# Eight exponentials, one per head and chunk, in the softmax of the first attention

**Profile.** One profiled execution on the slowest core, in us unless ns is written; L12 is line 12 of the kernel. 1 busy time (PEld: TensorE's weight loads), 2 busy tenths in 40 slices (PEclk: granted clock), 3 DMA queues, 4 the chain that ended last, 5 costly groups with the idle time before them and its releaser, 6 DMA issues. The chain is left out here.

```text
span 462.4 us, 8927 instructions
## 1 busy us (share of the span) xinstructions
PE 398.6 (86%) x3344; PEld 355.6 (77%) x3344; DVE 303.0 (66%) x582; ACT 195.0 (42%) x357; POOL 170.5 (37%) x152
## 2 busy tenths in 40 slices
PE   4798557899899989999989989997676999999992
PEld 3687547789788878978978978886653898989891
DVE  2556497759949958957966984994654456554533
ACT  4735921542543443433434253342430655545440
POOL 2101370326256075174253534614582714120301
PEclk9999967999999999999999999999795899999998
DMA  6853000001001001001000000030000000101011
GB/s 205 260 171 127 23 6 19 24 4 42 25 2 45 23 0 45 23 0 45 23 0 23 23 23 0 24 116 0 2 1 0 1 0 1 45 0 45 1 45 45
DMA packets 8517, 17.46 MB, mean 38 GB/s; under 512 B 1328, under 2 KB 2224, under 8 KB 8112
## 3 DMA queue, kind: packets, MB, share of 16 engines
q1 hardware_dynamic: 8496, 17.18, 11.4%
HBM read 15.08 MB, written 2.10 MB: 37 GB/s over the span
## 5 line engine op out<-in xcount | busy, mean ns | idle before, releaser
L1116 DVE TENSOR_TENSOR work_c<-bank,Mask 128x512 f32<-128x512 f32 x64 | 40.5, 685 | 10.0 <-PE bank L504 9.2
L970 DVE TENSOR_TENSOR hidl<-hid,hidh 128x512 fp32r<-128x512 f32 x32 | 26.8, 854 | 27.7 <-PE bank L655 14.4
L1289 POOL TENSOR_TENSOR rr<-rr,Half 128x32 f32<-128x32 f32 x8 | 44.1, 5517 | 0.6
L655 PE MATMUL bank<-W2h,hidh 128*128 128x256 f32 x128 | 36.0, 281 | 0.0
L951 ACT ACTIVATE hid<-bank,B 128x512 f32<-128x512 f32 x32 | 22.0, 688 | 33.0 <-PE bank L644 32.5
L655 PE MATMUL bank<-W2l,hidh 128*128 128x256 f32 x128 | 35.9, 280 | 0.0
L655 PE MATMUL bank<-W2h,hidl 128*128 128x256 f32 x128 | 35.8, 280 | 0.0
L1293 POOL TENSOR_TENSOR xTpl<-xTp,xTph 128x512 fp32r<-128x512 f32 x8 | 12.4, 1547 | 51.3 <-ACT xTph L687 51.2
L521 PE MATMUL bank<-work_c,work_b 128*32 128x128 f32 x512 | 27.4, 287 | 3.4 <-DVE work_c L1116 3.4
L504 PE MATMUL bank<-work_c 32*128 32x256 f32 x256 | 28.2, 408 | 0.8 <-ACT qxT L818 0.4
L521 PEld LDWEIGHTS bank<-work_c,work_b 128*32 128x32 f32 x512 | 20.3, 114 | 7.8 <-DVE work_c L1116 4.9
(11 more groups left out here) (231 smaller groups left out, 1324.9 us busy)
## 6 DMA issues: line engine op xcount, KB each, us to landing
work_c<-in_x_feat SPq DMA_DIRECT2D x8, 256.0 KB, 2.6
xTp<-in_x_feat SPq DMA_DIRECT2D x8, 256.0 KB, 2.5
xres<-in_x_tok SPq DMA_DIRECT2D x8, 256.0 KB, 2.6
cT<-in_c_feat SPq DMA_DIRECT2D x8, 256.0 KB, 2.6
W<-in_w SPq DMA_DIRECT2D x2, 1024.0 KB, 5.2
out_rows<-xo SPq DMA_DIRECT2D x4, 512.0 KB, 2.6
work_b<-in_rope SPq DMA_DIRECT2D x1, 1024.0 KB, 6.2
W<-in_wf SPq DMA_DIRECT2D x1, 256.0 KB, 2.8
```

The lines of the kernel that those rows point to most:

```text
L655: last = mm(bank[4 + t // 2][:, (t % 2) * D:(t % 2 + 1) * D], h[:, f % HR, t * P:(t + 1) * P], w[:, f, :], start=f == 0 and t % 2 == 0 and ...
L970: v.tensor_tensor(dst, src, upper.bitcast(F32), ALU.subtract).then_inc(done, 1)
L1116: v.tensor_tensor(quarters(Sb[:, n % RS, :], 4), quarters(bank[4 + n % RS][:], 4), causal_four, ALU.mult).then_inc(s_Sb, 1)
L1289: g.tensor_tensor(dst, dst, Half[:, 0:n], ALU.pow).then_inc(s_done, 1)
```

**Old kernel.**

| | before |
|---|---|
| median of 3 runs | 465.8 us (465.63 to 466.03) |
| the profiled execution | 464.52 us |
| its span | 462.4 us |
| PE busy | 398.6 us, 86% of the span |
| DVE busy | 303.0 us, 66% |
| ACT busy | 195.0 us, 42% |
| POOL busy | 170.5 us, 37% |

**Task.**

```python
logits = jnp.einsum('bhk,bhkm->bhm', q_t * scale, hk)
p = jax.nn.softmax(logits, axis=-1)
hv = hv * ge[..., :, None] + s_t[..., :, None] * v_t[..., None, :]
o_t = jnp.einsum('bhm,bhmv->bhv', p, hv)
...
o = o * jax.lax.rsqrt(jnp.mean(o * o, axis=-1, keepdims=True) + NORM_EPS) * g_norm_w
```

**Patch.** ScalarE's one exponential over 128 x 512 becomes eight over 128 x 64, each with its own column of the scaled negative maximum as bias and its sum written to a column of `Zs` by the same instruction. VectorE's subtraction of the maximum becomes a multiplication of the 128 x 8 tile of maxima by -1/32; VectorE's reduction to `Zs` goes. GpSimd squares `Zs` after the exponentials, and the next row's maxima and exponentials wait for the readers of the row before.

```diff
--- before.py
+++ after.py
@@ -177,7 +177,7 @@
     s_Sp, s_Sm = sem("S_psum"), sem("S_masked")
     s_kbTp, s_kbT = sem("kbT_psum"), sem("kbT")
     s_Lp, s_lg, s_mx, s_lc, s_pe = sem("L_psum"), sem("logits"), sem("logit_max"), sem("logits_shifted"), sem("p_exp")
-    s_Z, s_zz, s_pa, s_paTp, s_paT = sem("p_sum"), sem("p_sum_sq"), sem("p_decayed"), sem("paT_psum"), sem("paT")
+    s_zz, s_pa, s_paTp, s_paT = sem("p_sum_sq"), sem("p_decayed"), sem("paT_psum"), sem("paT")
     s_PTp, s_PT, s_Hvp, s_Hv = sem("PT_psum"), sem("PT_masked"), sem("Hv_psum"), sem("Hv")
     s_Op, s_osq, s_ms, s_rn0, s_rn, s_on = sem("O_psum"), sem("O_sq"), sem("O_ms"), sem("rn_var"), sem("rn"), sem("O_normed")
     s_onTp, s_onT, s_Yp, s_yA = sem("onT_psum"), sem("onT"), sem("Y_psum"), sem("yA")
@@ -757,7 +757,11 @@
             def a_exp(i):
                 act.wait_ge(s_lc, i + 1)
                 after(act, s_onTp, i)
-                activation(pe_x[:], lg[:], ACT.Exp, scale=1.0 / 32.0).then_inc(s_pe, 1)
+                after(act, s_zz, i)
+                for n in range(NC * HA):
+                    last = activation(pe_x[:, n * MA:(n + 1) * MA], lg[:, n * MA:(n + 1) * MA], ACT.Exp, scale=1.0 / 32.0,
+                                      bias=mx[:, n:n + 1], accum_out=Zs[:, n:n + 1])
+                last.then_inc(s_pe, 1)
 
             def a_state(i):
                 act.wait_ge(s_Hvp, i + 1)
@@ -1043,15 +1047,13 @@
                     v.scalar_tensor_tensor(packed(lg[:, g * D:(g + 1) * D]), packed(eq[:, g * D:(g + 1) * D]), BIG, used(2 + g),
                                            ALU.min, ALU.mult).then_inc(s_lg, 1)
                 dve.wait_ge(s_lg, 2 * i + 2)
+                after(dve, s_pe, i)
                 v.tensor_reduce(mx[:], heads(lg[:], HA), AX.X, ALU.max).then_inc(s_mx, 1)
                 dve.wait_ge(s_mx, i + 1)
-                v.tensor_tensor(heads(lg[:], HA), heads(lg[:], HA), per_head(mx[:], HA, MA), ALU.subtract).then_inc(s_lc, 1)
+                v.tensor_scalar(mx[:], mx[:], -1.0 / 32.0, None, ALU.mult).then_inc(s_lc, 1)
 
             def a_sum(i):
                 dve.wait_ge(s_pe, i + 1)
-                after(dve, s_zz, i)
-                v.tensor_reduce(Zs[:], heads(pe_x[:], HA), AX.X, ALU.add).then_inc(s_Z, 1)
-                dve.wait_ge(s_Z, i + 1)
                 v.scalar_tensor_tensor(pa[:], eq[:], BIG, pe_x[:], ALU.min, ALU.mult).then_inc(s_pa, 1)
 
             def a_weights(i):
@@ -1294,7 +1296,7 @@
 
 
             def a_decayed(i):
-                pool.wait_ge(s_Z, i + 1)
+                pool.wait_ge(s_pe, i + 1)
                 g.tensor_tensor(zz[:], Zs[:], Zs[:], ALU.mult).then_inc(s_zz, 1)
 
             def a_norm(i):
```

**After the run.** Run time went up by 2.4%.

The changed kernel takes 476.8 us (475.56 to 479.3, 4 runs), the kernel before 465.9 us (465.63 to 466.22, 4 runs): a ratio of 1.024, 95% interval 1.0193 to 1.0287, 10.9 us more.

The account below looks back on a forecast made before the run. TensorE was taken as nearly full, held up at the retention scores by ScalarE's longer chain. 1.8 - 0.2 = 1.6 us in each of seven rows, 11 us, plus about 1 us for the first: 465.8 + 12 = 478 us, range 470 to 487.

Parts of the forecast that it names:

- the main mechanism: At the retention scores: whatever ScalarE adds beyond about 0.2 us holds TensorE up, and the work behind waits.
- TensorE is nearly full and ScalarE's order decides: Where the change acts: TensorE 34.46 of 37.00 us busy, ScalarE only 14.83, but its order matters.
- The size of a short exponential: On ScalarE: 0.3 us each for 64 columns with sum, 2.4 us for eight, 1.8 us more than before.
- The idle time that takes it up: Ahead of the retention scores' first weight load: TensorE's 0.21 us idle absorbs about 0.2 us of ScalarE's extra.
- Which rows pay: The seven rows that share a step with the retention: 1.6 us each, 11 us together.
- VectorE's saving counts for nothing: On VectorE: subtraction (0.69 us) and reduction (0.67 us) removed, less about 0.1 us for the multiplication; counted as nothing.
- The first row: The first batch row, outside the seven that share a step with the retention: about 1 us more.

Follow-up runs that it names:

- VectorE's part alone: Kernel before with VectorE's subtraction replaced by the small multiplication and its reduction left out, ScalarE's one exponential kept, softmax not computed: 462.3 us, ratio 0.9967.
- bias but no read-out: Changed kernel with eight exponentials and their bias, but no sum in the same instruction; VectorE's reduction is back: 472.8 us, ratio 1.0175.
- the cut alone: Kernel before with its one exponential cut into eight of 128 x 64, no bias or read-out, VectorE's work unchanged: 466.5 us, ratio 1.0026.

**Why the prediction was right, and where its steps were off.**

The forecast was 478 us, in a range of 470 to 487, with 0.91 for slower; measured were 476.8 us. The direction and the main mechanism were right. That the number came within 1.2 us is partly luck: the forecast counted too much for rows 1 to 7 (11 us against 9.0) and nothing for TensorE's clock (1.8 us in the profiled pair).

**The main cause.** On ScalarE the eight exponentials stand ahead of the copies of the retention's values and queries, which TensorE needs next. They keep ScalarE 2.13 us longer, 0.6 us of which was idle time, and a batch row went from 37.26 to 38.77 us. With six spare exponentials behind the old single one, and the softmax as it was, a row was 38.20 us; with the changed kernel's eight moved ahead of a copy for which ScalarE used to sit idle, a row was 37.78 us and the kernel took 470.4 us, 5.6 us more than before instead of 10.9.

**TensorE is nearly full and ScalarE's order decides: right.** ScalarE was busy 42% of the span, and 2 us more on it still reached the end. The trace shows the value copy waiting behind the exponentials although its input was there. The Trainium skill, "TensorE: Matmul & The Clock Gate", section "Architectural detail: the array is 16× 32×32, not 1× 128×128", on engine queue depths, calls ScalarE's queue strict first in, first out. This trace agrees: the copy began 0.09 us after the last read-out had begun, 1.86 us after the end that the trace gives for the last matmul that made its input.

**The size of a short exponential: 0.3 us estimated, 0.331 us measured.** The extra was 2.13 us a row and not 1.8. Of the difference 0.25 us is the size of the eight; 0.1 us is that the forecast took off the length of the one exponential, 0.62 us, while the next instruction could start 0.52 us after it. The forecast had reasoned that short instructions don't get cheap in proportion, from copies of 64 x 128 at 0.28 us. The runs take the 0.331 us apart: 0.146 us bare, 0.093 us for the bias from a tile, 0.092 us for the read-out of the sum. The Trainium skill, "ScalarE: Activation LUTs", section "What ACT_TABLE_LOAD costs", has 186 ns plus 0.833 ns per element for an activation, 93 ns more for an operand that points at a column, and an overlap of 93 ns between neighbours. An estimate from that page for 64 columns is 239 ns long and 146 ns apart without the bias, 333 ns long and 240 ns apart with it. The traces agree: 244 ns and 335 ns long (medians), 0.146 and 0.239 us apart.

**The idle time that takes it up: 0.2 us forecast, 0.6 us measured.** The forecast took the way from the exponential to the copy of the queries, qxT, as almost without a gap, and read the room at the retention scores alone, where TensorE's weight load had idled 0.21 us. But the value copy began 0.91 us after the exponential where it could have begun after 0.52: 0.39 us of room. The scores began 0.72 us after the qxT copy began and, once TensorE waited for it, 0.53 us after: 0.19 us more. Together that is 0.58 us. And most of the wait is one step ahead of the scores, at the state product (0.97 us of wait in the row shown, 0.35 us at the scores). By luck the two errors of size nearly cancel: 1.8 - 0.2 = 1.6 us a row forecast, 1.51 us measured.

**Which rows pay: seven forecast, six measured.** The five rows from 2 to 6 paid 7.6 us together and row 7 1.4 us up to its last part. Row 1 paid nothing. Before, ScalarE idled 1.20 us for VectorE ahead of its exponential and 1.78 us for TensorE ahead of the value copy; after, 0.68 and 0.17 us. So there was room for all eight, and the copy was still released by TensorE. From that copy to ScalarE's copy just ahead of row 2's exponentials (rgTh) it took 33.62 us before and 33.64 us after. Sum over the seven: 9.0 us, against 11 in the forecast.

**VectorE's saving counts for nothing: right for rows 2 to 6.** With VectorE's part alone a row was 37.25 us, as before. In rows 0 and 1 ScalarE does wait for VectorE, and waited 0.5 us less with the short multiplication (in row 0 3.13 instead of 3.65 us). In row 0 of the changed kernel TensorE's transposes of the weighted exponentials still waited longer, 2.47 instead of 1.58 us, and in row 1 TensorE's wait before the state product stayed at 0.59 us.

**The clock: missing from the forecast.** Behind the attention of row 7 the granted clock of TensorE fell to 0.50 for 6.7 us (331.5 to 338.2) in which it had been 1.00 before, and the stretch to the next rgTh copy took 28.98 instead of 27.14 us, 1.84 us of the 13.6 between the two profiled spans. The same happened with the six spare exponentials (29.03 us) and with bias but no read-out (28.98 us), and not with the exponentials moved forward (27.35 us), with the cut alone (26.98 us) or with VectorE's part alone (27.08 us). So this loss goes with rows that are longer by 0.8 us or more, in all seven traces. That TensorE's waits in row 7 cause it is possible and was not isolated.

**The first row: 1 us forecast, 2.0 us measured, of which part is the clock's.** From row 0's first exponential to ScalarE's copy of the next input row (xTph) it took 9.81 us before and 12.83 us after, 3.02 us more. Part of that was hidden, as the exponentials began 1.02 us earlier (31.99 instead of 33.01 us), which leaves 2.0 us: 0.52 us is the shorter wait for VectorE, the other 0.5 us lay ahead of the softmax. With the cut alone (0.65 us more on ScalarE) the same way was 0.64 us longer, with bias but no read-out (1.39 us more) 1.39 us: here nothing takes the extra up, so an estimate from these two is that 2.1 of the 3.0 us are the exponentials' own. The remaining 0.9 us goes with the granted clock, 0.72 on average between 36 and 42 us instead of 1.00.

**Open: what lowers the clock in row 0.** The six spare exponentials and the eight moved forward had the low clock as well (0.83 on average between 36 and 46 us, as in the changed kernel); the cut alone, bias without read-out, and VectorE's part alone did not (1.00). Six spare ones add 1.44 us and eight without read-out 1.39 us, so the length of ScalarE's extra work doesn't tell the two apart. The 0.7 us lost between that copy and the value copy of row 1 shows in the same three kernels (39.51, 39.41 and 39.19 us, against 38.79 before and 38.69 to 38.79 in the others) and is open with it.

**What to carry to other kernels.**

Read an engine's cost from what stands behind the instruction in its queue, not from its busy share: here ScalarE was busy 42% of the time and everything beyond 0.6 us ahead of the copies was paid in full in rows 2 to 6, while 1.2 us less on VectorE bought nothing there. Look for the idle time along the whole way to the engine that is full, not at its last wait alone: it was 0.39 us at one copy and 0.19 us at the next. When one long activation is split so that it takes a bias or a sum per group, count each piece with its bias operand and its read-out (0.331 us for 64 columns here, against 0.146 us bare). If the split is wanted all the same, put it where its engine idles and its input is there already: with the move the kernel was 5.6 us slower than before instead of 10.9.

**What was not expected of the hardware.**

The parts of a short activation add up almost exactly. Medians and ranges (ns) of the 128 x 64 exponential with bias and read-out, in the changed kernel:

```profile
L762 ACT ACTIVATE work_a<-work_a,mx x64: 331/335/348, 32.0 to 314.4; 128x64 f32<-128x64 f32 x64
L762 ACT ACTIVATION_READ_ACCUMULATOR work_a<-work_a,mx x64: 185/188/193, 32.2 to 314.7; 128x1 f32 x64
```

and bare, with the cut alone:

```profile
L761 ACT ACTIVATE work_a<-work_a x64: 238/244/257, 34.4 to 305.2; 128x64 f32<-128x64 f32 x64
```

The read-out is shown 188 ns long but moves the next exponential by only 92 ns: it begins 0.24 us after its exponential, which is shown 335 ns long, so the two overlap. The bias adds 91 ns to the length (335 against 244) and 93 ns to the distance (0.239 against 0.146 us).
